# Second expert layer's tiles gather the residual rows, add to them at the down product, and scatter rows into the output

## The chip, the cores and the metric

The kernel runs on one core of one Trainium2 chip. The metric is the device time of one execution in microseconds (us), the median of several runs. Engines are named as in the profile: PE (TensorE), PEld (its weight loads), DVE (VectorE), ACT (ScalarE), POOL (GpSimd), SP (SyncE). ACTq, SPq and POOLq are the sequencers that issue DMAs.

## The reference

`x` holds 8 batches of 112 rows (896 rows of 512 numbers). Two layers follow each other; each is an attention over a context and then a feed-forward part, both added to `x`:

```python
x = x + attention0(layernorm(x), ctx, mask)
x = x + ffn0(layernorm(x))        # 64 experts, 6 for each row, and a shared expert
x = x + attention1(layernorm(x), ctx)
x = x + ffn1(layernorm(x))        # 8 experts, 1 for each row
```

The change concerns the last line. Each row of `h = layernorm(x)` goes to the one expert with its highest router logit. There it becomes `(silu(h @ gate.T) * (h @ up.T)) @ down.T` with an inner width of 352, is multiplied by the softmax weight of that expert among its top two, and is added to its own row of `x`. The sum is the output.

## The kernel before

**Stages.** The program is written for five engines by hand; each engine has its own instruction stream, and semaphores order them. The stages follow each other in time: attention of layer 0 (to about 117 us), router and shared expert of layer 0 (to about 266), expert tiles of layer 0 (to about 700), attention of layer 1 batch by batch with the router's input rows at the end of each batch (to about 990), routing of layer 1 (to about 1011), expert tiles of layer 1 (to about 1095), and the sum and store of the output.

**Expert tiles.** The rows of each expert stand in tiles of 128 slots. Layer 1 has one tile for each of its 8 experts and up to 6 further tiles for experts with more than 128 rows. The engines loop over pairs of tiles (`z` is 0 or 1); the number of turns is known at run time only (`pairs`), and here layer 1 has 5 turns, 10 tiles. Layer 0 has 70 tiles. Slots that no row fills have token 0 in layer 1's table of ids.

**One turn of layer 1's loop**, by engine:

- POOL (`gather_tiles`, L565 to L583) gathers the normalised rows of the next pair from the HBM array `xrows` into `xg`, one indirect DMA for each tile (L571). It waits for the ids (`idcur`) and for the transposes that read `xg` last.
- PE (`tiles`, L871 to L901) computes gate and up products of both tiles (L888, 96 matmuls), then for each tile the down product (L898) and the transposes of the next pair's tile (L825). The down product waits until both down results of the turn before are copied (`y_copied`).
- ACT (`tiles`, L668 to L687) applies silu (L679, L680), copies each down result from PSUM to `ysb` (L685), and stores it to the HBM array `yrows` (L687).
- DVE (`tiles`, L1282 to L1301) multiplies silu and up (L1296, L1297), copies the transposed rows to `xgT` (L1285), on which the next pair's gate product waits, and stages the next ids (L1287).
- SP (`load_tiles`, L486 to L507) loads each expert's weights, gate, up, down, when their buffers come free.

**After the loop.** POOL waits for all stores (`results_stored`, L585), then gathers for each batch the 112 result rows from `yrows` into `y1` (L645). DVE multiplies them by the row's weight and adds the residual `x_all` (L1589). SP stores each batch to the output (L524).

**Around it.** Slots that belong to no expert's tile must read as zeros, so ACT stores zeros into `yrows` of both layers early (L725): 10752 KB for layer 0, then 1536 KB for layer 1. In ACT's stream the next instructions are the exponentials of layer 0's weights (`weigh`, L662) and the silu of the shared expert (L733). In layer 1's attention ACT stores the normalised rows of each batch to `xrows` (`store_rows`, L778). In layer 1's routing, DVE marks which slot each row takes (`mark_slots`, L1248 to L1258), PE multiplies the marks out into a table of token ids (`place_ids`, L867), and DVE takes it from PSUM (`take_ids`, L1275).

In layer 0's shared expert, PE works on six groups of columns (L966), 16 matmul instructions each. Groups alternate between two sets of PSUM banks, so that from the third group on each waits for DVE's product L1403 two groups back. Behind its second and third product DVE has routing work of layer 0 in its stream (`tables`, `token_rows`).

Of the kernel before, what the change touches and what calls it, by code (L numbers as in the profile page):

```python
# [29 lines left out]
FREE, FREE_DMA = 2, 16  # L30
MAGIC = 1.5 * 2.0 ** 23
NEG = 1e30
SCALE0 = float(D) ** -0.5
# [31 lines left out]
class LayerSemaphores:  # L65
    def __init__(self, sem, gated):
# [22 lines left out]
        self.y_copied = sem("y_copied")  # L89
        self.y_zeroed = sem("y_zeroed")  # L90
        self.gathered_a = sem("gathered_a")
# [14 lines left out]
class Semaphores:  # L106
    def __init__(self, sem):
# [33 lines left out]
        self.out_taken = sem("out_taken")  # L141
        self.out_stored = sem("out_stored")
        self.pT_copied = sem("pT_copied")
# [33 lines left out]
        self.x1_ready = sem("x1_ready")  # L177
        self.x4_ready = sem("x4_ready")
        self.x_loaded = sem("x_loaded")
# [10 lines left out]
        self.ctxT1 = (self.ctxT1_even, self.ctxT1_odd)  # L190
        self.y1_gathered = [sem(f"y1_gathered{b}") for b in range(B)]

# [16 lines left out]
def build(nc, a, out):  # L209
    ctx = ExitStack()  # L210
    with ctx:
# [65 lines left out]
        iota2 = sb("iota2", [P, 64])  # L277
        tokid = sb("tokid", [P, B])
        zeros = sb("zeros", [P, D])

# [24 lines left out]
        bk = sb("bk", [P, DC])  # L305
        idcur = sb("idcur", [P, 2], I32)
        amax = sb("amax", [S, 1])
        sxq = sb("sxq", [S, 1])
# [60 lines left out]
        marks = area_s.take(S, B * P).rearrange("p (b q) -> p b q", b=B)  # L369
        tilemarks = area_s.take(S, B * NT1).rearrange("p (b t) -> p b t", b=B)  # L370
        reached = area_s.take(S, B * (NT1 - 1)).rearrange("p (b t) -> p b t", b=B)
# [3 lines left out]


        y1 = [area_s.tensor[0:S, b * D:(b + 1) * D] for b in range(B)]

# [20 lines left out]
        sdiag = area_h.take(S, S)  # L399
        sxb = area_h.take(P, S)  # L400


        layers = []
        for n, cfg in enumerate(LAYERS):
# [34 lines left out]
            L.xrows = dram(f"xrows{n}", [T, D])  # L439
            L.yrows = dram(f"yrows{n}", [(E + X) * P, D])  # L440
            L.s = LayerSemaphores(lambda name: ctx.enter_context(nc.semaphore(f"{name}{n}")), L.gated)
            layers.append(L)
        L0, L1 = layers

        idrow = sb("idrow", [L0.NT, P])
# [14 lines left out]
        def _(sp):  # L460
# [59 lines left out]
            load_tiles(L1)  # L520
            with sp.Fori(0, B) as b:
                sp.wait_ge(s.x4_ready, b + 1)
                alone(sp)
                sp.dma_start(out[b], x_all[:, b, :]).then_inc(s.out_stored, 16)  # L524
            sp.wait_ge(s.out_stored, 16 * B)


        @block.gpsimd
        def _(pool):
# [15 lines left out]
            last.then_inc(s.const_ready, 1)  # L545

# [18 lines left out]
            def gather_tiles(L):  # L565
                pool.wait_ge(L.s.rows_stored, FREE_DMA + 16 * B)
                pool.wait_ge(L.s.tiles_known, 1)

                def gather(z):
                    alone(pool)  # L570
                    pool.indirect_dma_start(  # L571
                        out=xg[:, z, :], out_offset=None, in_=L.xrows,
                        in_offset=bass.IndirectOffsetOnAxis(ap=idcur[:, z:z + 1], axis=0)).then_inc(L.s.gathered[z], 16)

                for z in range(2):
                    pool.wait_ge(L.s.id_staged, z + 1)
                    gather(z)

                with pool.Fori(0, pairs(pool, L)) as i:
                    for z in range(2):  # L580
                        pool.wait_ge(L.s.id_staged, 2 * i + z + 3)
                        pool.wait_ge(L.s.xT_ps, 2 * i + z + 1)
                        gather(z)  # L583

            def results_stored(L):  # L585
# [55 lines left out]
            gather_tiles(L1)  # L641
            results_stored(L1)
            for b in range(B):
                alone(pool)
                pool.indirect_dma_start(  # L645
                    out=y1[b], out_offset=None, in_=L1.yrows,
                    in_offset=bass.IndirectOffsetOnAxis(ap=L1.rowi[:, b:b + 1], axis=0)).then_inc(s.y1_gathered[b], 16)


        @block.scalar  # L650
        def _(act):

            for sem in (*L0.s.y_stored, *L1.s.y_stored, L0.s.rows_stored, L1.s.rows_stored):
                act.nop().then_inc(sem, FREE_DMA)
            for sem in (L0.s.h_ready, L0.s.y_copied, L1.s.y_copied):
                act.nop().then_inc(sem, FREE)
# [11 lines left out]
            def tiles(L):  # L668
                act.wait_ge(L.s.tiles_known, 1)
                act.wait_ge(L.s.y_zeroed, 16)  # L670
# [139 lines left out]
            for L in layers:  # L810
                act.wait_ge(L.s.rows_stored, FREE_DMA + 16 * B)


        @block.tensor
        def _(pe):
# [363 lines left out]
        def _(dve):  # L1179
# [68 lines left out]
            def mark_slots():  # L1248
# [6 lines left out]
                dve.tensor_tensor(marks, iotap.unsqueeze(1).broadcast_to([S, B, P]), place.unsqueeze(2).broadcast_to([S, B, P]), ALU.is_equal)  # L1255
                done(dve.tensor_tensor(tilemarks, iota64[0:S, 0:L1.NT].unsqueeze(1).broadcast_to([S, B, L1.NT]),
                                       tileof.unsqueeze(2).broadcast_to([S, B, L1.NT]), ALU.is_equal))
                dve.tensor_tensor(tilemarks, tilemarks, tokid[0:S, :].unsqueeze(2).broadcast_to([S, B, L1.NT]), ALU.mult).then_inc(s.marks_ready, 1)  # L1258

# [12 lines left out]
            def take_ids(L):  # L1272
                dve.wait_ge(L.s.ids_ps, 1)
                dve.memset(L.ids[:, L.NT:], 0)
                dve.tensor_copy(L.ids[:, 0:L.NT], bank[7][:, 0:L.NT]).then_inc(L.s.ids_ready, 1)  # L1275
                dve.wait_ge(L.s.ids_ready, 1)
# [5 lines left out]
            def tiles(L):  # L1282
# [8 lines left out]
                with dve.Fori(0, pairs(dve, L)) as i:  # L1291
                    if L.gated:
                        for z in range(2):
                            dve.wait_ge(L.s.sil_ready, 2 * i + z + 1)
                            dve.wait_ge(L.s.down_done, FREE + 2 * i)
# [3 lines left out]
                    for z in range(2):  # L1299
                        dve.wait_ge(L.s.up_done, FREE + 2 * i + z + 1)  # L1300
                        turned(i + 1, z)  # L1301

# [205 lines left out]
            def late_rows(b):  # L1508
# [129 lines left out]
```

## Time and profile before

| | |
|---|---|
| median of 3 runs | 1118.97 us (1118.04 to 1123.85) |
| the profiled execution, its time | 1118.38 us |
| its span, first to last instruction | 1116.6 us |
| PE busy | 981.7 us (88%) |
| DVE busy | 414.7 us (37%) |
| ACT busy | 282.6 us (25%) |
| POOL busy | 265.2 us (24%) |
| mean granted clock of TensorE | 0.941 of full speed |

1.8 us of the profiled execution's time lie outside its span. Times in the rows count from the span's start. "Idle before" an instruction is named with what released it, in square brackets. A DMA's time to landing counts from its issue to the event that tells its end.

### The profile page before, as it was taken

The numbers are of one execution on the slowest core, as the hardware profiler recorded it, in microseconds if no ns is written. First come the engines' busy times: TensorE is split into PE (matmuls) and PEld (weight loads), VectorE is DVE, ScalarE is ACT, GpSimd is POOL, SyncE is SP. The second block draws the span as 40 slices with busy tenths as digits, with TensorE's granted clock in tenths as the row PEclk, the third lists the DMA queues.
The fourth block names the chain that finished last, engine by engine and source line by source line (L and its number), as shares of the span: only waits on it lengthen the run. The fifth ranks groups of instructions, "written<-read, shape, count | busy, mean of one in ns | idle before, by whom it ended". The sixth has DMA issues, their size and how long they took to land.

```text
span 1116.6 us, 17530 instructions
## 1 busy us (share of the span) xinstructions
PE 981.7 (88%) x6073; PEld 695.8 (62%) x6073; DVE 414.7 (37%) x922; ACT 282.6 (25%) x690; POOL 265.2 (24%) x313
## 2 busy tenths in 40 slices
PE   4386889998999999999999996999999999638992
PEld 2244533535777777677777765777777777427881
DVE  3444661233111111111111114577787767551112
ACT  1111100010122221222221221555555555501220
POOL 2111027600111111111211136534354321002012
PEclk9688789997999999999999998999999999958996
DMA  7852927003999999999999974212212120405884
GB/s 237 240 193 95 377 95 217 3 19 114 336 349 344 339 349 341 350 344 351 345 345 341 341 279 120 85 35 85 87 50 65 59 59 23 152 9 202 314 292 150
DMA packets 78305, 226.93 MB, mean 203 GB/s; under 512 B 10396, under 2 KB 14832, under 8 KB 77624
## 3 DMA queue, kind: packets, MB, share of 16 engines
q1 hardware_dynamic: 44320, 151.99, 39.3%
q0 software_dynamic: 12736, 34.90, 10.1%
q10 hardware_dynamic: 21208, 39.48, 9.9%
q8 instruction: 26, 0.43, 0.2%
q14 instruction: 15, 0.12, 0.0%
HBM read 187.20 MB, written 39.14 MB: 203 GB/s over the span
## 4 chain that ended last, share of the span: by engine, by line
PE 62%; POOL 8%; DVE 7%; issue 6%; DMA 4%; ACTq 2%; ACT 2%; POOLq 0%; DVEq 0%
PE ps L888 22%; PE ps L898 19%; PE ps L825 5%; PE ps L966 5%; PE ps L977 4%; POOL area_t L597 3%; PE ps L997 3%; ACTq L725 2%; DMA area_w<-in_ctxT 2%; PE ps L1004 2%; POOL clo_odd L614 2%; DMA area_q<-in_ctxT 1%; PE ps L1029 1%; POOL chi_odd L611 1%; POOL clo_even L614 1%
## 5 line engine op out<-in xcount | busy, mean ns | idle before, releaser
L888 PE MATMUL ps<-area_t,area_w 128*128 128x128 f32 (+1 forms) x2160 | 249.0, 276 | 0.0
L888 PEld LDWEIGHTS ps<-area_t,area_w 128*128 128x128 f32 (+1 forms) x2160 | 244.4, 184 | 0.7 <-issue 0.7
L898 PE MATMUL ps<-area_w,area_t 128*128 128x512 f32 (+1 forms) x480 | 219.6, 593 | 0.1
L1285 DVE COPY area_t<-ps 128x512 f32<-128x512 f32 x84 | 58.1, 691 | 375.7 <-PE ps L825 375.6
L571 POOL DMA_INDIRECT area_t<-xrows,idcur x84 | 79.5, 947 | 458.7 <-DVE idcur L1287 382.3
L898 PEld LDWEIGHTS ps<-area_w,area_t 128*128 128x128 f32 (+1 forms) x480 | 85.1, 191 | 76.8 <-issue 76.8
L685 ACT ACTIVATE area_t<-ps 128x512 f32<-128x512 f32 x80 | 47.8, 597 | 178.6 <-PE ps L898 178.6
L966 PE MATMUL ps<-area_h,area_s 128*128 128x448 f32 (+1 forms) x192 | 80.3, 580 | 8.2 <-DVE area_h L1403 7.7
L679 ACT ACTIVATE area_t<-ps 128x256 f32<-128x256 f32 x80 | 30.7, 383 | 214.9 <-PE ps L888 214.8
L825 PEld LDWEIGHTS ps<-ident,area_t 128*128 128x128 f32 (+1 forms) x360 | 46.1, 148 | 50.6 <-issue 47.9
L762 ACT ACTIVATE area_h<-ps,nmax 112x375 f32<-112x375 f32 x128 | 71.7, 573 | 0.1
L550 POOL TENSOR_TENSOR rstd<-veps,neghalf 112x1 f32<-112x1 f32 x32 | 21.1, 659 | 211.3 <-DVE veps L1191 161.7
L966 PEld LDWEIGHTS ps<-area_h,area_s 128*128 128x128 f32 (+1 forms) x192 | 36.7, 195 | 49.2 <-issue 40.6
L1478 DVE TENSOR_REDUCE nmax<-ps 112x2 f32<-112x750 f32 x64 | 58.1, 931 | 18.9 <-PE ps L1029 18.6
L825 PEld LDWEIGHTS ps<-ident,area_h 112*125 112x125 f32 (+1 forms) x416 | 52.5, 184 | 18.6 <-issue 10.7
L770 ACT ACTIVATE area_h<-ps 125x672 f32<-125x672 f32 x64 | 46.8, 731 | 62.9 <-PE ps L825 61.7
L825 PE MATMUL ps<-ident,area_t 128*128 128x128 f32 (+1 forms) x360 | 55.6, 280 | 6.8 <-DMA area_t<-xrows,idcur 4.9
L825 PE MATMUL ps<-ident,area_h 112*125 112x112 f32 (+1 forms) x416 | 57.2, 275 | 4.5 <-ACT area_h L774 2.5
L561 POOL DMA_INDIRECT idtab<-tokid,rowi x48 | 45.5, 948 | 63.1 <-issue 63.1
L597 POOL DMA_INDIRECT area_t<-yrows,rowi x48 | 47.1, 980 | 18.5 <-issue 13.2
L977 PE MATMUL ps<-area_s,area_h 128*112 128x512 f32 (+1 forms) x96 | 44.3, 607 | 3.8 <-DVE ids L1275 2.5
L935 PE MATMUL ps<-area_a,area_t 125*112 125x512 f32 x48 | 24.7, 677 | 21.7 <-DMA area_a<-in_ctx 21.7
(226 smaller groups left out, 1167.4 us busy)
## 6 DMA issues: line engine op xcount, KB each, us to landing
area_w<-in_w SPq DMA_DIRECT2D x70, 704.0 KB, 5.9
area_w<-in_w SPq DMA_DIRECT2D x70, 512.0 KB, 4.5
yrows<-area_t ACTq DMA_DIRECT2D x80, 256.0 KB, 5.7
area_w<-in_w2l SPq DMA_DIRECT2D x70, 192.0 KB, 6.2
yrows<-zeros ACTq DMA_DIRECT2D x1, 10752.0 KB, 30.3
area_w<-in_ctxT SPq DMA_DIRECT2D x12, 750.0 KB, 12.4
area_w<-in_gate SPq DMA_DIRECT2D x10, 704.0 KB, 4.2
area_w<-in_up SPq DMA_DIRECT2D x10, 704.0 KB, 5.6
```

What stands on the lines that cost most here:

```text
L571: pool.indirect_dma_start(out=xg[:, z, :], out_offset=None, in_=L.xrows, in_offset=bass.IndirectOffsetOnAxis(ap=idcur[:, z:z + 1], axis=0) ...
L597: pool.indirect_dma_start(out=gath[:, k, :], out_offset=None, in_=L0.yrows, in_offset=bass.IndirectOffsetOnAxis(ap=L0.rowi[:, b * L0.K + k ...
L685: act.activation(ysb[:, z, :], bank[4 + z], ACT.Copy).then_inc(L.s.y_copied, 1)
L762: act.activation(pr[:, q, :], bank[2 + q][0:S, 0:M], ACT.Exp, bias=nmax[:, h:h + 1], accum_out=prsum[:, b % 2, h:h + 1]).then_inc(s.p_read ...
L770: act.activation(prT[:, 2 * pair:2 * pair + 2, :], ps[0:MP, 0:2, 0:MC * S], ACT.Copy).then_inc(s.pT_copied, 1)
L825: last = pe.transpose(dst[:, c * rows:(c + 1) * rows], src[:, c * w:(c + 1) * w], iden[0:rows, 0:rows])
L888: last = pe.matmul(bank[(2, 6)[n] + z][0:w, j * P:(j + 1) * P], w1[:, z, n, c * I + c0:c * I + c0 + w], xgT[:, z, c * P:(c + 1) * P], star ...
L898: last = pe.matmul(bank[4 + z], hT[0:w, z, j * P:(j + 1) * P], rhs, start=(j == 0), stop=(j == 2))
L966: last = pe.matmul(bank[2 * (n % 2) + g][0:w, 0:TH], sgu[:, c, g * SH + c0:g * SH + c0 + w], xnT_all[:, c, h * TH:(h + 1) * TH], start=(c ...
L977: last = pe.matmul(bank[4 + t % 2][0:S, :], hsT[0:w, n, t * S:(t + 1) * S], sd[0:w, n, :], start=(n == 0), stop=(n == len(SCH) - 1))
L1285: dve.tensor_copy(xgT[:, z, :], bank[z]).then_inc(L.s.xT_ready, 1)
L1478: dve.tensor_reduce(nmax[:, h:h + 2], ps[0:S, 2 + 2 * pair:4 + 2 * pair, 0:M], AX.X, ALU.max, negate=True).then_inc(s.max_ready, 1)
```

## The change

- Each tile of layer 1 also gathers the residual rows of its tokens into a new buffer `x3g`, from a new HBM array `x3rows` that ACT stores batch by batch beside `xrows`.
- DVE replaces ACT's copy of the down result: one operation multiplies it by the weight of each slot and adds the gathered residual.
- POOL scatters the tile's rows straight into the output, waits until both scatters of the turn have landed, and only then lets the next turn's ids be staged (`out_free`).
- Empty slots get id 1024, beyond the 896 rows; gathers and scatters of layer 1 have a bounds check that leaves such rows out. The table of ids is made beside a table of weights by the same matmuls (28 columns in place of 14).
- `yrows` of layer 1, its zeros, the gathers, sums and stores after the loop are gone.

The diff, cut to its core (`NOBODY = 1024`):

```diff
@@ gather_tiles (POOL)
-                pool.wait_ge(L.s.rows_stored, FREE_DMA + 16 * B)
+                pool.wait_ge(L.s.rows_stored, FREE_DMA + (32 if L.gated else 16) * B)
...
                     pool.indirect_dma_start(
                         out=xg[:, z, :], out_offset=None, in_=L.xrows,
                         in_offset=bass.IndirectOffsetOnAxis(ap=idcur[:, z:z + 1], axis=0),
+                        bounds_check=T - 1, oob_is_err=False).then_inc(L.s.gathered[z], 16)
...
                 with pool.Fori(0, pairs(pool, L)) as i:
                     for z in range(2):
                         pool.wait_ge(L.s.id_staged, 2 * i + z + 3)
                         pool.wait_ge(L.s.xT_ps, 2 * i + z + 1)
                         gather(z)
+                    if L.gated:
+                        for z in range(2):
+                            pool.wait_ge(s.out_id_staged, 2 * i + z + 1)
+                            alone(pool)
+                            pool.indirect_dma_start(
+                                out=x3g[:, z, :], out_offset=None, in_=x3rows,
+                                in_offset=bass.IndirectOffsetOnAxis(ap=outcur[:, z:z + 1], axis=0),
+                                bounds_check=T - 1, oob_is_err=False).then_inc(s.x3_gathered[z], 16)
+                        for z in range(2):
+                            pool.wait_ge(L.s.y_copied, FREE + 2 * i + z + 1)
+                            alone(pool)
+                            pool.indirect_dma_start(
+                                out=out_rows, out_offset=bass.IndirectOffsetOnAxis(ap=outcur[:, z:z + 1], axis=0),
+                                in_=x3g[:, z, :], in_offset=None,
+                                bounds_check=T - 1, oob_is_err=False).then_inc(L.s.y_stored[z], 16)
+                        for z in range(2):
+                            pool.wait_ge(L.s.y_stored[z], 16 * (i + 1))
+                            pool.nop().then_inc(s.out_free, 1)
@@ end of POOL's stream
             gather_tiles(L1)
-            results_stored(L1)
-            for b in range(B):
-                alone(pool)
-                pool.indirect_dma_start(
-                    out=y1[b], out_offset=None, in_=L1.yrows,
-                    in_offset=bass.IndirectOffsetOnAxis(ap=L1.rowi[:, b:b + 1], axis=0)).then_inc(s.y1_gathered[b], 16)
@@ tiles (ACT)
-                    for z in range(2):
+                    for z in range(0 if L.gated else 2):
                         act.wait_ge(L.s.down_done, FREE + 2 * i + z + 1)
                         act.wait_ge(L.s.y_stored[z], FREE_DMA + 16 * i)
                         act.activation(ysb[:, z, :], bank[4 + z], ACT.Copy).then_inc(L.s.y_copied, 1)
@@ zeros (ACT)
-            for L in layers:
-
-                act.dma_start(L.yrows[L.E * P:L.NT * P, :].rearrange("(t p) d -> p t d", p=P),
-                              zeros[:].unsqueeze(1).broadcast_to([P, L.X, D])).then_inc(L.s.y_zeroed, 16)
+            act.dma_start(L0.yrows[L0.E * P:L0.NT * P, :].rearrange("(t p) d -> p t d", p=P),
+                         zeros[:].unsqueeze(1).broadcast_to([P, L0.X, D])).then_inc(L0.s.y_zeroed, 16)
             weigh(L0)
@@ store_rows (ACT)
                 act.dma_start(L1.xrows[b * S:(b + 1) * S, :], xn[:, b % Z, :]).then_inc(L1.s.rows_stored, 16)
+                act.dma_start(x3rows[b * S:(b + 1) * S, :], x_all[:, b, :]).then_inc(L1.s.rows_stored, 16)
@@ place_ids (PE)
-                    last = pe.matmul(bank[7][:, 0:L1.NT], marks[:, b, :], tilemarks[:, b, :], start=(b == 0), stop=(b == B - 1))
+                    last = pe.matmul(bank[7][:, 0:2 * L1.NT], marks[:, b, :], tilemarks[:, b, :, :], start=(b == 0), stop=(b == B - 1))
@@ mark_slots (DVE)
+                done(dve.tensor_tensor(tilemarks[:, :, 1, :], tilemarks[:, :, 0, :], L1.wts[:].broadcast_to([S, B, L1.NT]), ALU.mult))
@@ take_ids (DVE)
+                    dve.tensor_copy(wslot[:], bank[7][:, L.NT:2 * L.NT])
+                    last = dve.tensor_scalar(L.ids[:, 0:L.NT], bank[7][:, 0:L.NT], -1.0, float(NOBODY), ALU.mult, ALU.add)
@@ tiles (DVE)
                 with dve.Fori(0, pairs(dve, L)) as i:
                     if L.gated:
                         for z in range(2):
+                            if z:
+                                for y in range(2):
+                                    dve.wait_ge(s.out_free, FREE + 2 * i)
+                                    dve.tensor_copy(wcur[:, y:y + 1], wslot[:, bass.ds(2 * i + y, 1)])
+                                    dve.tensor_copy(outcur[:, y:y + 1], L.ids[:, bass.ds(2 * i + y, 1)]).then_inc(s.out_id_staged, 1)
                             dve.wait_ge(L.s.sil_ready, 2 * i + z + 1)
...
                     for z in range(2):
                         dve.wait_ge(L.s.up_done, FREE + 2 * i + z + 1)
+                        if L.gated:
+                            dve.wait_ge(s.out_id_staged, 2 * i + z + 1)
+                            dve.wait_ge(L.s.down_done, FREE + 2 * i + z + 1)
+                            dve.wait_ge(s.x3_gathered[z], 16 * (i + 1))
+                            dve.scalar_tensor_tensor(x3g[:, z, :], bank[4 + z], wcur[:, z:z + 1], x3g[:, z, :],
+                                                     ALU.mult, ALU.add).then_inc(L.s.y_copied, 1)
                         turned(i + 1, z)
@@ late_rows (DVE)
-                    dve.wait_ge(L1.s.rows_stored, FREE_DMA + 16 * b)
+                    dve.wait_ge(L1.s.rows_stored, FREE_DMA + 32 * b)
@@ end of DVE's stream
             tiles(L1)
-            for b in range(B):
-                dve.wait_ge(s.y1_gathered[b], 16)
-                dve.scalar_tensor_tensor(x_all[:, b, :], y1[b], L1.wts[:, b, :], x_all[:, b, :],
-                                         ALU.mult, ALU.add).then_inc(s.x4_ready, 1)
@@ end of SP's stream
-            with sp.Fori(0, B) as b:
-                sp.wait_ge(s.x4_ready, b + 1)
-                alone(sp)
-                sp.dma_start(out[b], x_all[:, b, :]).then_inc(s.out_stored, 16)
-            sp.wait_ge(s.out_stored, 16 * B)
```

## Rows read from the trace of the kernel before

**Rows 1.** Windows: busy time of each engine, PEclk, DMA share, GB/s.

```profile
170.00:260.00 90.00, 84.30 (x225) 35.01 (x224) 26.48 (x48) 7.58 (x11) 38.64 (x41) 0.99 0.25 74
...
1011.00:1095.00 84.00, 84.00 (x578) 69.11 (x577) 13.66 (x40) 17.23 (x34) 9.45 (x10) 0.99 0.75 265
1095.00:1117.00 22.00, 0.66 (x5) 0.36 (x3) 6.75 (x10) 0.60 (x1) 7.70 (x8) 0.58 0.59 179
```

**Rows 2.** Chain that ended last, end of the run: start, duration, what.

```profile
1095.26 0.61 ACT area_t L685
...
1096.03 2.05 DMA yrows<-area_t
...
1098.12 0.76 issue
1098.88 0.95 POOL area_s L645
...
1100.13 0.94 POOL area_s L645
...
1112.96 0.75 DVE x_all L1589
```

**Rows 3.** The same chain, one turn of layer 1's loop.

```profile
1045.62 10.64 PE ps L888 x96
1056.26 2.58 PE ps L898 x6
...
1062.30 10.64 PE ps L888 x96
```

**Rows 4.** DMA issues: sizes, median us to landing, in the loop, single issues, after it.

```profile
yrows<-area_t ACTq DMA_DIRECT2D x10, 256.0 KB, 6.0
area_t<-xrows,idcur POOLq DMA_INDIRECT x10, 5.9
...
yrows<-area_t ACTq DMA_DIRECT2D x1, 256.0 KB, 8.1
...
area_s<-yrows,rowi POOLq DMA_INDIRECT x1, 3.3
```

**Rows 5.** Layer 1's gathers by source line: least, median and greatest us to landing.

```profile
DMA to landing us min/median/max: 3.3/5.7/7.0
```

**Rows 6.** Costliest groups: busy us, mean ns of one, idle before, releaser.

```profile
L1285 DVE COPY area_t<-ps 128x512 f32<-128x512 f32 x84 | 58.1, 691 | 375.7 <-PE ps L825 375.6
```

**Rows 7.** ACT's zero stores by source line: shortest, median, longest issue in ns.

```profile
L725 ACTq DMA_DIRECT2D yrows<-zeros x2: 413/11030/21646, 112.7 to 113.2; - x2
```

**Rows 8.** Timeline after it: start us, duration us, engine, line, idle before and releaser.

```profile
132.93 0.41 PE L844 MATMUL ps<-onesb,chosen 112*64 112x1 bf16 x8
...
135.17 0.20 DVE L1214 TENSOR_REDUCE wsum<-wexp 112x8 f32<-112x48 f32 x1 [5.35 <-ACT wexp L662]
...
137.76 8.69 PE L966 MATMUL ps<-area_h,area_s 128*128 128x448 f32 x16 [4.41 <-DVE area_h L1403]
...
146.63 6.28 PE L966 MATMUL ps<-area_h,area_s 128*128 128x448 f32 x16
147.06 0.62 DVE L1403 TENSOR_TENSOR area_h<-area_h,ps 128x448 f32<-128x448 f32 x1 [7.34 <-ACT area_h L733]
...
162.52 7.92 PE L966 MATMUL ps<-area_h,area_s 128*64 128x448 f32 x16 [3.29 <-DVE area_h L1403]
```

**Rows 9.** Windows of the third group, columns as in the first group.

```profile
137.70:140.00 2.30, 2.24 (x3) 1.18 (x4) 1.88 (x7) 0.00 (x0) 0.00 (x0) 0.50 1.03 384
...
143.00:146.40 3.40, 3.40 (x11) 1.45 (x10) 0.00 (x0) 0.00 (x0) 0.00 (x0) 1.00 1.02 375
```

**Rows 10.** Timeline of layer 1's routing, and a store of normalised rows.

```profile
1000.17 0.27 DVE L1258 TENSOR_TENSOR area_s<-area_s,tokid 112x112 f32<-112x112 f32 x1
...
1000.50 3.49 PEld L867 LDWEIGHTS ps<-area_s 112*128 112x128 f32 x16 [3.85 <-DVE area_s L1258]
...
839.00 0.31 ACTq L778 DMA_DIRECT2D xrows<-xn  x1
```

More of the change, by code:

```diff
@@ L31 @@
 MAGIC = 1.5 * 2.0 ** 23
+NOBODY = 1024
 NEG = 1e30
@@ L89, in __init__ @@
         self.y_copied = sem("y_copied")
-        self.y_zeroed = sem("y_zeroed")
+        self.y_zeroed = None if gated else sem("y_zeroed")
         self.gathered_a = sem("gathered_a")
@@ L141, in __init__ @@
         self.out_taken = sem("out_taken")
-        self.out_stored = sem("out_stored")
+        self.out_free = sem("out_free")
+        self.out_id_staged = sem("out_id_staged")
         self.pT_copied = sem("pT_copied")
@@ L190, in __init__ @@
         self.ctxT1 = (self.ctxT1_even, self.ctxT1_odd)
-        self.y1_gathered = [sem(f"y1_gathered{b}") for b in range(B)]
+        self.x3_gathered_a = sem("x3_gathered_a")
+        self.x3_gathered_b = sem("x3_gathered_b")
+        self.x3_gathered = (self.x3_gathered_a, self.x3_gathered_b)
 def early_norm(b):
@@ L278, in build @@
         tokid = sb("tokid", [P, B])
+        awayid = sb("awayid", [P, B])
         zeros = sb("zeros", [P, D])
@@ L306, in build @@
         idcur = sb("idcur", [P, 2], I32)
+        outcur = sb("outcur", [P, 2], I32)
+        wcur = sb("wcur", [P, 2])
+        wslot = sb("wslot", [P, 8 + 6])
         amax = sb("amax", [S, 1])
@@ L369, in build @@
         marks = area_s.take(S, B * P).rearrange("p (b q) -> p b q", b=B)
-        tilemarks = area_s.take(S, B * NT1).rearrange("p (b t) -> p b t", b=B)
+        tilemarks = area_s.take(S, B * 2 * NT1).rearrange("p (b n t) -> p b n t", b=B, n=2)
         reached = area_s.take(S, B * (NT1 - 1)).rearrange("p (b t) -> p b t", b=B)
@@ L374, in build @@
         iotap = area_s.take(S, P)
-        y1 = [area_s.tensor[0:S, b * D:(b + 1) * D] for b in range(B)]
         area_h = Area(sb("area_h", [P, DC * T + len(SCH) * TH + 2 * TH]))
@@ L400, in build @@
         sxb = area_h.take(P, S)
+        x3g = area_h.again().take(P, 2 * D).rearrange("p (z d) -> p z d", z=2)
         layers = []
@@ L439, in build @@
             L.xrows = dram(f"xrows{n}", [T, D])
-            L.yrows = dram(f"yrows{n}", [(E + X) * P, D])
+            if n == 0:
+                L.yrows = dram(f"yrows{n}", [(E + X) * P, D])
             L.s = LayerSemaphores(lambda name: ctx.enter_context(nc.semaphore(f"{name}{n}")), L.gated)
@@ L443, in build @@
         L0, L1 = layers
+        x3rows = dram("x3rows", [T, D])
+        out_rows = out.rearrange("b s d -> (b s) d")
         idrow = sb("idrow", [L0.NT, P])
@@ L544, in _ @@
                                  allow_small_or_imprecise_dtypes=True)
-            last.then_inc(s.const_ready, 1)
+            made.done(last)
+            pool.tensor_scalar(awayid[:], tokid[:], -1.0, float(NOBODY), ALU.mult, ALU.add).then_inc(s.const_ready, 1)
             def rsqrt(value, z=0):
@@ L570, in gather @@
                     alone(pool)
-                    pool.indirect_dma_start(
-                        out=xg[:, z, :], out_offset=None, in_=L.xrows,
-                        in_offset=bass.IndirectOffsetOnAxis(ap=idcur[:, z:z + 1], axis=0)).then_inc(L.s.gathered[z], 16)
+                    if L.gated:
+                        pool.indirect_dma_start(
+                            out=xg[:, z, :], out_offset=None, in_=L.xrows,
+                            in_offset=bass.IndirectOffsetOnAxis(ap=idcur[:, z:z + 1], axis=0),
+                            bounds_check=T - 1, oob_is_err=False).then_inc(L.s.gathered[z], 16)
+                    else:
+                        pool.indirect_dma_start(
+                            out=xg[:, z, :], out_offset=None, in_=L.xrows,
+                            in_offset=bass.IndirectOffsetOnAxis(ap=idcur[:, z:z + 1], axis=0)).then_inc(L.s.gathered[z], 16)
                 for z in range(2):
@@ L641, in _ @@
             gather_tiles(L1)
-            results_stored(L1)
-            for b in range(B):
-                alone(pool)
-                pool.indirect_dma_start(
-                    out=y1[b], out_offset=None, in_=L1.yrows,
-                    in_offset=bass.IndirectOffsetOnAxis(ap=L1.rowi[:, b:b + 1], axis=0)).then_inc(s.y1_gathered[b], 16)
         @block.scalar
         def _(act):
-            for sem in (*L0.s.y_stored, *L1.s.y_stored, L0.s.rows_stored, L1.s.rows_stored):
+            for sem in (*L0.s.y_stored, L0.s.rows_stored, L1.s.rows_stored):
                 act.nop().then_inc(sem, FREE_DMA)
-            for sem in (L0.s.h_ready, L0.s.y_copied, L1.s.y_copied):
+            for sem in (L0.s.h_ready, L0.s.y_copied, L1.s.y_copied, s.out_free):
                 act.nop().then_inc(sem, FREE)
@@ L669, in tiles @@
                 act.wait_ge(L.s.tiles_known, 1)
-                act.wait_ge(L.s.y_zeroed, 16)
+                if not L.gated:
+                    act.wait_ge(L.s.y_zeroed, 16)
                 with act.Fori(0, pairs(act, L)) as i:
@@ L810, in _ @@
             for L in layers:
-                act.wait_ge(L.s.rows_stored, FREE_DMA + 16 * B)
+                act.wait_ge(L.s.rows_stored, FREE_DMA + (32 if L.gated else 16) * B)
         @block.tensor
@@ L1255, in mark_slots @@
                 dve.tensor_tensor(marks, iotap.unsqueeze(1).broadcast_to([S, B, P]), place.unsqueeze(2).broadcast_to([S, B, P]), ALU.is_equal)
-                done(dve.tensor_tensor(tilemarks, iota64[0:S, 0:L1.NT].unsqueeze(1).broadcast_to([S, B, L1.NT]),
+                done(dve.tensor_tensor(tilemarks[:, :, 0, :], iota64[0:S, 0:L1.NT].unsqueeze(1).broadcast_to([S, B, L1.NT]),
                                        tileof.unsqueeze(2).broadcast_to([S, B, L1.NT]), ALU.is_equal))
-                dve.tensor_tensor(tilemarks, tilemarks, tokid[0:S, :].unsqueeze(2).broadcast_to([S, B, L1.NT]), ALU.mult).then_inc(s.marks_ready, 1)
+                done(dve.tensor_tensor(tilemarks[:, :, 1, :], tilemarks[:, :, 0, :], L1.wts[:].broadcast_to([S, B, L1.NT]), ALU.mult))
+                dve.tensor_tensor(tilemarks[:, :, 0, :], tilemarks[:, :, 0, :], awayid[0:S, :].unsqueeze(2).broadcast_to([S, B, L1.NT]),
+                                  ALU.mult).then_inc(s.marks_ready, 1)
             def further_experts(L):
@@ L1273, in take_ids @@
                 dve.wait_ge(L.s.ids_ps, 1)
-                dve.memset(L.ids[:, L.NT:], 0)
-                dve.tensor_copy(L.ids[:, 0:L.NT], bank[7][:, 0:L.NT]).then_inc(L.s.ids_ready, 1)
+                dve.memset(L.ids[:, L.NT:], NOBODY if L.gated else 0)
+                if L.gated:
+                    dve.tensor_copy(wslot[:], bank[7][:, L.NT:2 * L.NT])
+                    last = dve.tensor_scalar(L.ids[:, 0:L.NT], bank[7][:, 0:L.NT], -1.0, float(NOBODY), ALU.mult, ALU.add)
+                else:
+                    last = dve.tensor_copy(L.ids[:, 0:L.NT], bank[7][:, 0:L.NT])
+                last.then_inc(L.s.ids_ready, 1)
                 dve.wait_ge(L.s.ids_ready, 1)
```

4 lines of the change are left out of this document (3 added, 1 removed).

## The prediction

> **What bounds the kernel now.** I read the windows by stage first, then the chain that ended last, stage by stage. In layer 1's tile loop PE is busy for all of 84.0 us [rows 1], so there only what delays PE counts. The chain of one turn is PE's alone: 10.64 us of gate and up products, then for each tile 2.58 us of down product and 0.44 us of transposes, 16.68 us from turn to turn [rows 3]. After the loop PE does nothing for the last 22 us [rows 1]: the chain goes from ACT's copy at 1095.26 to the store of the results, to POOL's gathers one by one, to DVE's sum, to the end at 1116.6 [rows 2]. That tail lies wholly on the path, and the change replaces it.
>
> A third place is far from the edit's name. ACT issues two zero stores at 112.7 us; one issue takes 0.41 us, the other 21.6 us [rows 7]. ACT can do nothing else meanwhile, and DVE idles 5.35 us for ACT's exponentials and PE 4.41 us for DVE's product [rows 8]. The change takes the second store away.
>
> **Part 1, the tail.** Removed: ACT's copy, the store to yrows, eight gathers, eight sums, eight output stores. In their place: when the last down product ends (1095.26, where ACT's copy starts now), DVE's multiply-add, priced as the 0.75 us one [rows 2], to 1096.0; POOL wakes, 0.76 us as now between the landed store and the first gather [rows 2], to 1096.8; one scatter. The trace has no scatter of 2 KB rows. Lower bound: the plain store of such a tile, 2.05 us [rows 2]. Upper bound: an undisturbed gather, 3.3 us from issue [rows 4]. I take 3.3, since POOL issues both. The end comes at 1100.1 in place of 1116.6: **-16.5 us** (between -17.8 and -16.5). The first tile's scatter is issued 3 us sooner and is covered.
>
> **Part 2, the loop.** DVE gets two multiply-adds (0.75 us) for ACT's two copies; DVE is busy 13.66 of 84 us [rows 1], and the copy to xgT (0.69 us [rows 6]) has, behind the first multiply-add, the other down product and transposes (3.02 us) as cover. The danger is POOL's new cycle. POOL must see both scatters of a turn landed before it goes on to the next gathers, and the residual gathers stand behind those. DVE waits for the residual, and behind that wait stands the copy to xgT, on which PE's next gate product waits. The cycle, from the second scatter of one turn to that of the next: the scatter's landing Ls; POOL wakes, 0.8; two further starts after the first gather, 1.25 us apart (1098.88 to 1100.13 [rows 2]), to the first residual gather, 2.5; its landing Lg; multiply-add, copy, multiply-add, 0.75 + 0.69 + 0.75 = 2.2; POOL wakes, 0.8. In sum 6.3 + Ls + Lg, against PE's 16.68. The limit is Ls + Lg = 10.4.
>
> Lg: ten gathers in the loop land in 5.9 us, 7.0 at most, 3.3 at least [rows 4, 5]. Ls: ten stores of a tile take 6.0 us, 8.1 at most, where weights load, 2.05 without [rows 2, 4]. With 6.0 + 5.9 the cycle is 18.2 us, 1.5 above PE's. Turn 0 does not pay it (nothing is to be scattered before it, and its gathers were issued early); turns 1, 2 and 3 do; in the last the weights are loaded and landings shorten. **+4.6 us**. Bounds: nothing, with the undisturbed 2.05 + 3.3; 3 x 4.7 = 14 with 8.1 + 7.0. I take the medians because the new transfers run among the same weight loads. The Trainium skill, "DMA: Bandwidth & Descriptors", section "Anatomy of one DMA — SWDGE (gpsimd) path", says that such a DMA takes about 2.0 us plus its bytes over 436 GB/s, mostly for the receipt of the write; for a tile of 256 KB I estimate 2.6 us from it, a cycle of 11.5 us, and a loop term of nothing. By the undisturbed gather the trace comes near it; in the loop, with the DMA engines 75% busy, it does not.
>
> The other new wait on DVE, for out_free ahead of the second product of silu and up, has the second silu and the second down product behind it. It ends when the scatters land, about 7.5 us into the turn (second scatter at 1.5, Ls 6.0); the second down product comes at 10.64 + 3.02 = 13.7. Cover 6 us, so nothing; if it were gone, PE would wait microsecond for microsecond. ACT loses two copies and two store issues in a turn, all beside PE: nothing. Bytes hardly change: two stores go, two residual gathers and two scatters of filled rows come, and gathers leave out empty slots.
>
> **Part 3, the zero store.** Without it ACT does the exponentials when DVE's first results come, and DVE goes on where it now starts to idle, 5.35 us sooner (129.8). PE's routing matmuls end at 133.34 [rows 8], and its third group follows at once in place of 137.76: 4.4 us. That group took 8.69 us because the granted clock was 0.50 (1.2 GHz) after PE's idle stretch and 1.00 (2.4 GHz) only later [rows 9]; the next group, run at 1.00, took 6.28 [rows 8]. Without the idle stretch I take 6.28: another 2.4 us. From there all hangs together: DVE's product at 147.06 follows the third group, DVE's routing and quantising run from it to the product that releases PE at 162.52 [rows 8], and in the next 90 us PE is busy for 84.3 [rows 1]. **-6.8 us** carried to the tiles. Bounds: 0, if the first store alone holds ACT; -4.4, if the clock falls all the same; -6.8.
>
> **Part 4, the rest.** mark_slots gets one more step like L1258, 0.30 us with its wait, take_ids one small copy, about 0.2: **+0.5 us** on the path (0 to 1.5). The id matmuls get 28 columns; weight loads fill 3.49 of their time [rows 10], so nothing; without that cover, half a microsecond at most by the same row. ACT issues eight more stores of rows in attention, 0.31 us each [rows 10]: between 0 and 2.5 us. ACT idles often there and the issue runs beside an activation; I take **+0.2**. late_rows waits for two stores of the batch before, issued most of a batch earlier: nothing.
>
> **Sum.** 1116.6 - 16.5 + 4.6 - 6.8 + 0.5 + 0.2 = 1098.6, with the 1.8 us outside the span 1100.4: **1100 us**. The profiled execution (1118.38) stands 0.6 us below the median of the runs, inside their scatter.
>
> **Rivals.**
> - *The loop hides it all.* Landings stay under 10.4 together, as the undisturbed rows say. For it: fewer rows in each transfer, and PE's slack in each turn. Against: the loop's medians. 1100.4 - 4.6 = 1096. Chance 0.22.
> - *ACT stays held.* If one zero store is enough to hold ACT until it drains, part 3 gives nothing. For it: the two issues are long only together, and the first was never alone. Against: it returned in 0.41 us. 1107. Chance 0.15.
> - *POOL's cycle is long.* Scatters of rows into the output land slowly under weight loads, 8.1 + 7.0: +14 in place of +4.6, 1110; more if they are slower still. Chance 0.12, a third of it within 0.5% of now.
> - *Slower: the bounded transfers cost POOL more.* No row shows an indirect DMA with a bounds check; all take 0.95 us. Four such issues stand in the cycle. With d more for each, three turns pay 1.5 + 4d, the last pays 4d - 2.4, the final scatters 2d: 2.1 + 18d. Gains without the loop are 22.6 us, so at d = 1.1 (2.1 us for an issue) the change turns to a loss. At three times the price, d = 1.9, it is 1118.4 - 22.6 + 36.3 = 1132. For it: nothing in the trace speaks either way. Against: the gathers and the id scatters of layer 0 all have the one price. Chance 0.06.
>
> That the change doesn't do what it says I give nothing: each store after the loop is visibly gone from SP's stream.
>
> **How the numbers follow.** My forecast has 0.45. The range from 1094 to 1109 takes in the hidden loop (1096), held ACT (1107) and the forecast's own bounds, and leaves out the long and the dear cycle and some surplus: about 2 in 10. A measurement of this kernel can tell some 0.5% (5.6 us) from no change: faster is below 1113.4, slower above 1124.6. Faster 0.45 + 0.22 + 0.15 + 0.08 = 0.90, within 0.04, slower 0.06.
>
> **What would show it.** The last down product to the end: about 5 us in place of 21. ACT's silu of the shared expert without a wait of 21 us, PE's third group at about 133.4 and lasting 6.3. In layer 1's loop, turns of about 18.2 us in the middle, with DVE's multiply-add waiting for the residual gather. Turns of 16.7 would show the hidden loop. Indirect DMAs of 2 us or more on POOL, or an end more than 8 us after the last down product, would make the prediction wrong.

## The result and the profile after

The changed kernel takes **1113.14 us** (median of 20 runs, 1103.49 to 1120.59) against 1121.47 us before (20 runs, 1117.55 to 1126.31): ratio 0.9917, 95% interval 0.9898 to 0.9936. The ratio is formed over the single runs, without one of 1120.59 us that counts as slow, and so is not the quotient of the two medians. Faster by less than one per cent, and outside the predicted range (1094 to 1109); the gain is 8.3 us where 18 were forecast. The profiled execution took 1110.06 us, 8.3 us less than the one of before, so the two traces can be set against each other term by term.

| | before | after | forecast of the difference | measured |
|---|---|---|---|---|
| first product of layer 0's tiles | 268.3 | 259.2 | -6.8 | -9.1 |
| first gate product of layer 1's loop | 1011.09 | 1003.49 | -6.1 | -7.6 |
| layer 1's loop, to the end of the last down product | 84.1 | 93.6 | +4.6 | +9.4 |
| from there to the end of the span | 21.4 | 11.2 | -16.5 | -10.2 |

First the windows of the loop and of the tail, with the columns of [rows 1]:

```profile
1003.50:1097.10 93.60, 86.10 (x579) 70.26 (x579) 21.06 (x69) 11.86 (x25) 29.37 (x29) 0.98 0.70 239
1097.10:1108.30 11.20, 0.41 (x4) 0.17 (x2) 1.41 (x3) 0.00 (x0) 1.00 (x1) 0.64 0.02 6
```

The reader is to see two things against [rows 1]. In the loop PE is no longer busy all the time: 86.1 of 93.6 us, where it was 84.0 of 84.0. And the tail is 11.2 us in which PE, DVE and POOL together work under 3 us and the DMA engines are busy for 0.02 of the time; no long transfer can be its cause.

**The tail.** The timeline of the changed kernel's end:

```profile
1097.27 0.75 DVE L1341 SCALAR_TENSOR_TENSOR area_h<-ps,wcur,area_h 128x512 f32<-128x512 f32 x1 [1.58 <-PE ps L922]
...
1098.89 1.00 POOL L607 DMA_INDIRECT out<-area_h,outcur  x1 [1.97 <-DMA out<-area_h,outcur]
```

After these two nothing is shown as busy. What is left are the sequencers' DRAIN instructions, on the line that closes the program (durations in ns: least, median, greatest; then first and last start in us):

```profile
L214 SPq DRAIN  x1: 13/13/13, 1079.7 to 1079.7; - x1
...
L214 ACTq DRAIN  x1: 214/214/214, 1091.9 to 1091.9; - x1
L214 PEldq DRAIN  x1: 4483/4483/4483, 1093.1 to 1093.1; - x1
L214 DVEq DRAIN  x1: 874/874/874, 1097.9 to 1097.9; - x1
L214 POOLq DRAIN  x1: 6690/6690/6690, 1101.4 to 1101.4; - x1
```

The last scatter is issued at 1098.89 and lands 2.2 us later, at 1101.1. Then POOL's DRAIN runs from 1101.4 to 1108.1 and the span ends at 1108.3. The kernel before has the same instruction, here with POOL's last gather ahead of it, from its timeline (start and duration in us):

```profile
1107.79 0.93 POOL L645 DMA_INDIRECT area_s<-yrows,rowi  x1 [0.30 <-issue]
...
L211 POOLq DRAIN  x1: 13702/13702/13702, 1102.1 to 1102.1; - x1
```

Here the DRAIN was issued while POOL still worked on its gathers, and it ended at 1115.8, 7.1 us after POOL had issued the last of them. Beside it ran DVE's last sum at 1112.96 [rows 2] and the last output stores, with which the span ended at 1116.6.

**The loop.** PE's first products of the five turns start at 1003.49, 1020.78, 1042.45, 1060.70 and 1080.57: turns of 17.3, 21.7, 18.3 and 19.9 us, where all but the first took 16.68 before. The chain of waits through the two long ones (start, duration, what):

```profile
1022.33 5.97 DMA out<-area_h,outcur
...
1030.99 1.03 POOL area_t L578
...
1032.33 8.62 DMA area_h<-x3rows,outcur
...
1041.64 0.69 DVE area_t L1316
...
1042.45 7.07 PE ps L912 x48
...
1063.21 6.05 DMA out<-area_h,outcur
...
1071.93 1.03 POOL area_t L578
...
1073.26 5.80 DMA area_h<-x3rows,outcur
...
1080.57 10.90 PE ps L912 x96
```

In the turns that begin at 1020.78 and 1060.70 it is the cycle that the prediction wrote down: scatter lands, POOL issues the row gathers, the residual gather lands, DVE copies the rows to xgT, PE goes on. PE's timeline shows where PE waited in these turns:

```profile
1042.45 12.38 PE L912 MATMUL ps<-area_t,area_w 128*128 128x128 f32 x96 [4.69 <-DVE area_t L1316]
...
1060.70 10.80 PE L912 MATMUL ps<-area_t,area_w 128*128 128x128 f32 x96
...
1075.21 0.66 PE L849 MATMUL ps<-ident,area_t 128*128 128x128 f32 x4 [1.12 <-DMA area_t<-xrows,idcur]
...
1080.57 0.59 PE L912 MATMUL ps<-area_t,area_w 128*128 128x128 f32 x3 [1.69 <-DVE area_t L1316]
```

The windows behind the first of these waits, columns as above, show a cost that was not in the cycle:

```profile
1042.50:1044.50 2.00, 2.00 (x9) 2.00 (x10) 1.41 (x3) 0.00 (x0) 1.38 (x2) 0.50 0.87 265
1044.50:1046.50 2.00, 2.00 (x16) 2.00 (x15) 0.00 (x0) 0.00 (x0) 0.65 (x1) 0.73 0.52 197
1046.50:1048.00 1.50, 1.50 (x16) 1.50 (x15) 0.00 (x0) 0.00 (x0) 0.00 (x0) 1.00 0.00 0
```

The second turn is long because PE idled 4.69 us. The third is long although PE idled nowhere in it: after that stretch the granted clock was 0.50 (1.2 GHz), full only from 1046.5, and the 96 gate and up products took 12.4 us, where those of the next turn, at the full clock, took 10.8. The fourth lost 1.12 us to the row gathers and 1.69 us to the copy.

**The front.** The timeline of the changed kernel where ACT's second zero store was:

```profile
113.72 0.42 ACTq L748 DMA_DIRECT2D yrows<-zeros  x1
...
117.39 0.26 ACT L686 ACTIVATE wexp<-wexp 112x64 f32<-112x64 f32 x1 [3.10 <-DVE wexp L1226]
```

And PE's timeline from its routing matmuls on:

```profile
129.72 0.41 PE L868 MATMUL ps<-onesb,chosen 112*64 112x1 bf16 x8
130.06 6.28 PE L990 MATMUL ps<-area_h,area_s 128*128 128x448 f32 x16
```

One store alone is issued in 0.42 us, the exponentials follow as soon as DVE has their input, and PE's third group follows its routing matmuls at once and takes 6.28 us, against 4.41 us of idling and 8.69 us in [rows 8].

### The profile page after: what moved, and what is told of

It reads as the page before. It is cut to its first block, busy times and chain, and to the rows that moved or that the text cites. A ratio compares the mean times of both kernels' runs of the same rounds, so it can differ in the third digit from the quotient of the medians.

```text
span 1108.3 us, 17558 instructions
## 1 busy us (share of the span) xinstructions
PE 980.7 (88%) x6073; PEld 693.4 (63%) x6073; DVE 416.5 (38%) x946; ACT 277.2 (25%) x680; POOL 278.1 (25%) x326
## 3 DMA queue, kind: packets, MB, share of 16 engines
q0 software_dynamic: 13696, 35.43, 10.2%
## 4 chain that ended last, share of the span: by engine, by line
PE 59%; DVE 8%; POOL 8%; DMA 6%; issue 6%; ACT 2%; POOLq 0%; ACTq 0%; DVEq 0%
PE ps L912 20%; PE ps L922 17%; PE ps L849 5%; PE ps L990 5%; PE ps L1001 4%; POOL area_t L627 3%; PE ps L1021 3%; DMA area_w<-in_ctxT 2%; DMA area_h<-x3rows,outcur 2%; PE ps L1028 2%; POOL clo_odd L644 2%; DMA area_q<-in_ctxT 1%; DMA out<-area_h,outcur 1%; PE ps L1053 1%; DVE xn L1218 1%
## 5 line engine op out<-in xcount | busy, mean ns | idle before, releaser
L583 POOL DMA_INDIRECT area_t<-xrows,idcur x72 | 68.2, 947 | 373.4 <-DVE idcur L1318 353.2
L710 ACT ACTIVATE area_t<-ps 128x512 f32<-128x512 f32 x70 | 41.8, 597 | 156.4 <-PE ps L922 156.4
L990 PE MATMUL ps<-area_h,area_s 128*128 128x448 f32 (+1 forms) x192 | 76.6, 558 | 3.9 <-DVE area_h L1445 3.3
```

The source lines that it names most:

```text
L583: pool.indirect_dma_start(out=xg[:, z, :], out_offset=None, in_=L.xrows, in_offset=bass.IndirectOffsetOnAxis(ap=idcur[:, z:z + 1], axis=0) ...
L990: last = pe.matmul(bank[2 * (n % 2) + g][0:w, 0:TH], sgu[:, c, g * SH + c0:g * SH + c0 + w], xnT_all[:, c, h * TH:(h + 1) * TH], start=(c ...
```

## Experiments

Times are medians; ratios are formed as above, against the kernel before on the same chip. None of these kernels leaves out a part of the computation.

**1. Is the front's gain the second zero store's?** The kernel before, with only that store moved behind layer 0's tiles.

```diff
-            for L in layers:
+            def zero_rows(L):
                 act.dma_start(L.yrows[L.E * P:L.NT * P, :]...).then_inc(L.s.y_zeroed, 16)
+            zero_rows(L0)
             weigh(L0)
...
             act.nop().then_inc(s.tiles_through, 1)
+            zero_rows(L1)
```

> The kernel before with one edit: ACT issues layer 1's zero store behind layer 0's tiles instead of right behind layer 0's zero store. Theory (the second zero store holds ACT, and that is what the first 170 us of the changed kernel gained): ACT's exponentials come at about 118 us in place of 134.9, the shared expert ends about 8 us sooner, the run is 7 to 8 us shorter (ratio 0.993). Rival (the gain came from less DMA traffic, or from elsewhere): no change, ratio 1.000.

1114.39 against 1122.57 us, ratio 0.9935 (0.9914 to 0.9955): 7.3 us. Both stores are now short to issue:

```profile
L724 ACTq DMA_DIRECT2D yrows<-zeros x2: 404/410/416, 113.4 to 659.6; - x2
```

The exponentials come at 117.1, layer 0's tiles start at 258.9, and loop and tail are those of before (16.68 us a turn, 21.5 us). So this one line gives nearly all that the whole change gives: tail and loop together, -10.2 + 9.4 by the two traces, come to a microsecond.

**2 and 3. Is the tail's missing gain POOL's DRAIN?** The changed kernel and the kernel before, each without it.

```diff
-        block = ctx.enter_context(nc.Block())
+        block = ctx.enter_context(nc.Block(no_gpsimd_drain=True))
```

> The changed kernel without the DRAIN that POOL executes at the end of the program. Theory (after the last scatter has landed POOL's DRAIN keeps the program open for 6.7 us): the span ends about 0.3 us after the last scatter has landed, about 6.7 us sooner than in the changed kernel, ratio to the kernel before about 0.986. Rival (the time at the end belongs to the scatter itself or to the end of any program): some other wait fills the place, ratio stays at 0.992.

> The kernel before without POOL's DRAIN at its end. Theory (in the kernel before the DRAIN ran beside the last sums and stores, which end 0.4 us behind it): ratio 0.9995 to 1.000. Rival (the DRAIN costs its time in any kernel): 6 us less, ratio 0.994.

The changed kernel: 1109.51 us, ratio 0.9888 (0.9866 to 0.9910). Its span ends at 1108.5, 4.4 us after the last down product in place of 11.2, so the tail lost what the DRAIN had taken. The time shows less of it: 0.9888 against the changed kernel's 0.9917 is 3.3 us where 6.7 were expected, and the two intervals overlap. That profiled execution was 4 us late already at layer 0's tiles and 7 us at layer 1's loop; against the profile of run 9, which is as late there (1009.9 and 1010.7), its span is 7.6 us shorter. Run 8 takes the DRAIN from another version and gains 8 us by the ratios. The kernel before: 1122.48 us, ratio 1.0005 (0.9985 to 1.0025): nothing. The DRAIN is hidden in the one kernel and on the path in the other.

**4. Does the DRAIN wait, or work?** The changed kernel with POOL held back at its end by 30 small copies of ACT.

```diff
+            pool.wait_ge(s.idle, 30)
...
+            for n in range(30):
+                act.activation(idled, zeros[:], ACT.Copy).then_inc(s.idle, 1)
+                act.wait_ge(s.idle, n + 1)
```

> The changed kernel, with POOL held back at its end: after the loop ACT makes 30 small copies of zeros into an unused piece of area_s, and POOL waits for the last of them before the program ends. By ACT's copies of this size (0.6 us) this ends some 15 to 20 us after ACT's last silu, well after the last scatter has landed. Theory A, the DRAIN only waits for what is still on its way, so idle time ahead of it pays it off: POOL's DRAIN takes under 1 us and the program ends within 1.5 us of POOL's wait. Theory B, the DRAIN is work that starts only when it is issued, by the software DMAs issued since the one before: it takes 6.7 us again, and the program ends 6.7 to 7.5 us after the wait. The time itself is later than the changed kernel's in both cases and says nothing.

```profile
L215 POOLq DRAIN  x1: 6690/6690/6690, 1115.8 to 1115.8; - x1
```

6.69 us again, to the nanosecond, after POOL had had no DMA to issue for over 10 us (one run, 1124.74 us). Theory B: it is work that begins only when the instruction is reached, and idle time ahead of it doesn't pay it off.

**5. Can it be paid earlier?** The changed kernel with one more DRAIN on POOL ahead of layer 1's tiles, where POOL waits for DVE anyway.

```diff
+            pool.drain()
             gather_tiles(L1)
```

> The changed kernel with one more DRAIN on POOL, ahead of layer 1's gathers, where POOL waits some 15 us for the routing. Theory A (a DRAIN's time grows with the indirect DMAs issued since the one before: 34 ns for each of 200): the early one takes about 5.7 us beside other work, the last about 1.1 us; the run is 5.6 us shorter than the changed kernel, ratio about 0.987. Theory B (a DRAIN on POOL has a fixed price once DMAs were issued): both take about 6.7 us, the ratio stays at 0.992.

```profile
L671 POOLq DRAIN  x1: 4685/4685/4685, 977.9 to 977.9; - x1
...
L214 POOLq DRAIN  x1: 2671/2671/2671, 1103.0 to 1103.0; - x1
```

1107.83 us, ratio 0.9873 (0.9836 to 0.9910); the tail is 7.2 us. The time is the one that theory A gave, but neither theory's durations were met (5.7 and 1.1, or 6.7 twice): the last DRAIN fell by 4.0 us, to 2.67. 168 software DMAs stand ahead of the early one and 32 between the two, so a DRAIN is shorter when another one stands ahead of it, but not in proportion to the DMAs issued since. Estimated from these figures and from the 6.85 us of runs 6 and 7, which issue two more in layer 1, a software DMA of layer 1 adds about 0.08 us to the closing DRAIN (2.67 for 32, 0.16 for the two), and one of the 168 ahead only 0.024 (6.69 - 2.67 = 4.0 together). What tells the two kinds apart no run shows; the law is open.

**6 and 7. What makes the loop longer?** In one version the residual's part is done a turn ahead: the multiply-add writes to ysb, which is free in this layer, so that the next residual gather needn't wait for the scatter, and the residual's ids are staged a turn early. The other changes less: POOL goes straight on to its gathers, and DVE, which stages the ids later in the turn, waits for the scatters instead. In both, two gathers with empty slots alone, ahead of the loop, set the counts for the first turn, and POOL waits for all scatters after the loop.

```diff
# a turn ahead
-                in_offset=bass.IndirectOffsetOnAxis(ap=outcur[:, z:z + 1], axis=0),
+                in_offset=bass.IndirectOffsetOnAxis(ap=x3cur[:, z:z + 1], axis=0),
...
-                in_=x3g[:, z, :], in_offset=None,
+                in_=ysb[:, z, :], in_offset=None,
...
# in both versions
-                        for z in range(2):
-                            pool.wait_ge(L.s.y_stored[z], 16 * (i + 1))
-                            pool.nop().then_inc(s.out_free, 1)
...
-                                    dve.wait_ge(s.out_free, FREE + 2 * i)
+                                    dve.wait_ge(L.s.y_stored[y], FREE_DMA + 16 * i)
```

> The changed kernel with POOL's cycle cut: the multiply-add writes to a buffer of its own, ids for the residual gather are staged a turn ahead, and POOL waits for no scatter inside the loop (DVE does before it stages the next scatter's ids). Theory (the cycle scatter, landing, gathers, landing set the turns): turns of 16.7 us in place of 18.3 to 21.7, the loop 9 us shorter, ratio about 0.984. Rival (the extra transfers slow the weight loads and PE waits for those, whatever the order): turns stay above 18 us, ratio stays near 0.992.

> The changed kernel, where POOL goes from its scatters straight to the next pair's row gathers, and DVE waits for the scatters' landing before it stages the ids of the residual gather. Only the two row gathers (2.5 us) and one wake leave the cycle; scatter landing and residual landing stay in it. By the cycle: 4.2 + 6.0 + 7 = 17 us, so turns between 16.7 and 18 and about 6 us less than the changed kernel, ratio 0.986. If the row gathers' place does not matter and the residual's landing alone sets the turns: turns as in the changed kernel, 0.992. If POOL's wait was the whole cause: 16.7 in every turn, 0.984.

A turn ahead: 1104.52 us, ratio 0.9839 (0.9817 to 0.9862), turns of 17.6, 16.68, 16.67 and 16.68. POOL merely not waiting: 1106.76 us, ratio 0.9841 (0.9813 to 0.9870), turns of 19.1 and then 16.68 three times. The smaller edit does as much, the last of the three cases that were written down for it. Its residual gathers also landed sooner, in 4.0 us (2.4 to 6.5) against 5.7 in the changed kernel, so that part of its gain can be theirs; in the version a turn ahead they took 6.3 (2.5 to 7.7), and its turns are 16.68 all the same. POOL's timeline in the version that doesn't wait, over one turn:

```profile
1029.82 1.00 POOL L616 DMA_INDIRECT out<-area_h,outcur  x1 [1.93 <-DVE area_h L1348]
1031.12 1.05 POOL L577 DMA_INDIRECT area_t<-xrows,idcur  x1 [0.31 <-issue]
1032.47 1.03 POOL L577 DMA_INDIRECT area_t<-xrows,idcur  x1 [0.30 <-issue]
1037.36 1.00 POOL L609 DMA_INDIRECT area_h<-x3rows,outcur  x1 [3.85 <-DVE outcur L1336]
```

The same turn in the changed kernel:

```profile
1022.33 1.00 POOL L607 DMA_INDIRECT out<-area_h,outcur  x1 [1.94 <-DVE area_h L1341]
1029.65 1.04 POOL L578 DMA_INDIRECT area_t<-xrows,idcur  x1 [6.32 <-issue]
1030.99 1.03 POOL L578 DMA_INDIRECT area_t<-xrows,idcur  x1 [0.30 <-issue]
1032.33 1.00 POOL L600 DMA_INDIRECT area_h<-x3rows,outcur  x1 [0.30 <-issue]
```

The first row gather follows the scatter after 1.3 us in the one and after 7.3 us in the other. The row gathers need nothing of the scatter; they stood behind POOL's wait only because POOL takes its instructions in order. The releaser that the timeline names there is "issue"; the wait shows in the view of the scatter's own line, L607, where POOL's L578 waited for it 18.7 us in four times.

**8. Do the two add?** The version a turn ahead, also without the DRAIN.

> The edits of residual_ahead and no_drain together. If the two costs stand one behind the other, their gains add: the last down product to the end in about 4.4 us, turns of 16.7 us, about 6.8 us less than residual_ahead, ratio about 0.978. If something else fills the end, ratio stays at 0.984.

1096.69 us (1092.86 to 1102.1), ratio 0.9767 (0.9736 to 0.9797), tail 4.3 us, turns as in 6. The best version, and close to the 1096 that the rival with the hidden loop had given.

**9. The changed kernel again**, beside runs 5, 7 and 8.

> The changed kernel as it is, beside the others on one chip. Ratio 0.992 as measured; its trace shows whether the turns of 17.3, 21.7, 18.3 and 19.9 us and the DRAIN of 6.7 us come again. Should the turns be 16.7 here, the landings of the first trace were chance.

1116.12 us, ratio 0.9926 (0.9899 to 0.9953); turns of 18.2, 20.4, 19.4 and 18.9, tail 11.2 with a DRAIN of 6.69. The DRAIN took the same time again, and the loop lost as much (94.9 us in place of 93.6), though spread otherwise over the turns.

## Why the prediction missed

**Part 1, the tail, is the step that failed.** Its terms held: multiply-add to scatter 1.6 us (0.75 + 0.76 were taken), the landing 2.2 us (between its bounds 2.05 and 3.3, though the last tile was nearly empty: 80 packets, 0.01 MB, so a full tile's scatter is not shown). But "the end comes at 1100.1 in place of 1116.6" took the landing for the end of the program. What stands behind it, POOL's DRAIN, cost 6.7 us, shown by its removal (runs 2 and 3) and its constancy (run 4). It was to be found in the trace of before: not in the chain that ended last, where the output stores ended slightly later, but among POOL's own last instructions, 0.8 us ahead of the end and 7.1 us behind POOL's last gather. The prediction's own mark for this, an end more than 8 us after the last down product, was met with 11.2.

The Trainium skill, "VectorE: DVE Perf Modes", section "The DRAIN you can't avoid", tells apart from the pipeline's flush the DRAINs of the runtime's pre- and postamble, some 12 ns and constant on all five engines. Of the DRAINs on the line that closes this kernel SP's 13 ns is of that size; ACT's 214, DVE's 874, PE's 4483 and POOL's 6690 ns are not. Whether they are of that kind no run here shows; for their cost the measurement decides.

**Part 2, the loop: the cycle was there, its size was wrong, and one turn was lost to the clock.** The forecast said +4.6 us, as three turns of 18.2; it was +9.4, as turns 5.0, 1.6 and 3.2 us longer than 16.68, with 0.3 less in the first and last together. Run 6 takes the loss away by cutting the cycle, and run 7 by taking just POOL's wait out of it. Three things were missized. The fixed part of the cycle was put at 6.3 us; from the scatter at 1022.33 to that at 1044.13 it is 21.8 - 5.97 - 8.62 = 7.2, mostly since POOL wakes in 1.35 us and not 0.8, and its issues stand 1.34 us apart and not 1.25. The landing of 8.62 us lies above the 7.0 of [rows 5], which was taken as the worst case:

```profile
L600 POOL DMA_INDIRECT area_h<-x3rows,outcur x10: 997/1000/1002, 1013.2 to 1091.2; - x10
...
DMA to landing us min/median/max: 2.7/5.7/8.8
```

And the clock: part 3 counted the lower clock after a PE wait as a gain where the wait goes, and part 2 left it out where a wait comes; it cost 1.6 us.

The Trainium skill, "DMA: Bandwidth & Descriptors", section "Anatomy of one DMA — SWDGE (gpsimd) path", gives the fixed 2.0 us and the 436 GB/s from which the prediction estimated 2.6 us for a tile. The last scatter agrees with the fixed part (2.2 us for 0.01 MB, nothing else moving). The second of two row gathers ahead of the loop (0.43 MB together, nothing else moving) took 3.4 us, and the residual gathers' median under weight loads was 5.7; both are above the estimate, and the loop is decided by the latter.

DVE's wait for out_free, costed at nothing, is on the waits' list once, with 0.6 us; that held. What is late behind it is the residual gather, by a step that the sum of the cycle did not have: its ids are staged behind the turn's first silu, at 1052.17 in the third turn, where that silu itself was late by the lower clock. The two residual gathers there came at 1053.12 and 1054.43, the second landed at 1061.5, and the next scatter at 1063.21 started the fourth turn's cycle late. This is read from the trace and was not isolated by a run.

**Part 3, the zero store, held**: -6.8 forecast, 7.3 measured alone (5 to 10 by run 1's interval). The profiled difference of 9.1 holds more than the edit: in the profiled run of before the granted clock was 0.50 also from 115 to 121 us, ahead of the store's effect, and 1.00 in the one after. That changes from execution to execution: run 3, with the store, had 1.00 there, and run 9, without it, 0.50. Set against run 9, which had the clock of before, the forecast comes out to the figure: the third group starts at 133.34, and layer 0's tiles at 261.5, 6.8 us sooner. The rival that ACT stays held (1107) fell with the issue of 0.42 us.

**Part 4 held.** From the last router logits to layer 1's loop: 21.2 us before, 21.8 after (+0.5 forecast for the routing). ACT's extra stores show in no batch: five batches take 35.5 to 36.1 us in both. The seventh took 23.4 us before and 26.4 after, but the kernel before took 27.7 in run 3 and the changed one 23.4 in run 5, so that is not the change's.

**The rivals.** The long cycle (1110) came nearest, with a loop term of 9.4 between the forecast's 4.6 and its 14, but its time leaves out the DRAIN, and agrees for the wrong reason. The dear bounded transfers fell: an indirect DMA with a bounds check took 1.00 to 1.03 us of POOL (medians of the three kinds), against 0.95 [rows 2]. The sum with what was measured: 1098.6 + 6.3 for the tail + 4.8 for the loop - 1.5 for what lies ahead = 1108.2; the span of the profiled run is 1108.3.

## What to carry to other kernels

Before a tail is taken away, list the last instruction of every engine, the closing ones of the sequencers too, and what each stands behind: the end is whichever of them is left, and the chain that ended last shows only the winner. On an engine that takes its instructions in order, put a wait for a landing where the landed data are needed, behind the independent issues and not ahead of them. And where an edit makes PE wait, count the clock after the wait as well as the wait.

## What the runs showed of the hardware

- POOL's DRAIN at the end of the program took 6.69 us in three profiled runs with 200 software DMAs (the changed kernel twice, and run 4), whether POOL's last DMA instruction had ended 1.5 or 12 us before; 6.85 us with two more software DMAs (runs 6 and 7); 4.69 and 2.67 us when split (run 5).
- One zero store of 10752 KB is issued in 0.42 us; a second one right behind it held ACT's sequencer for 21.6 us [rows 7]. Issued at 659.6 us, far from the first, it took no longer than the first.
- Indirect transfers of up to 128 rows of 2 KB landed in 2.1 to 8.8 us in one loop of the same kernel. The shortest are those of the last, nearly empty tiles: the four gathers issued from 1087 us on moved 0.07 MB together, with no other transfer beside them, and landed in 2.1 to 2.7 us.
